# A product of ones ahead of late transposed score products, expert weights loaded apart from their tiles, and a new step order

## The diff under test

From unit 14 of attention 2 on (18 of 32 units), each of the four `B.st` steps of a unit begins with one bf16 matmul of a 128x128 block of ones by 512 columns of ones into the first of its two banks. It stands ahead of the wait for the row of maxima, and the score product that follows starts the bank anew. The weights of an expert tile become a SyncE step of their own (`S.wts`) that needs the slot table of that half but not its scatter; the tile itself still needs the scatter. At the start, ten small row loads and the `pli` load signal another semaphore, so that the first projections of attention 0 wait for `wq0` and `wk0` alone. The scheduler's weights are new, and with them the order of all engines.

```diff
-LOAD = {"PE": 2.5, "ACT": 2, "DVE": 0.8, "POOL": 2.5, "SP": 1.0}
-TRANSFER = {"S.tile": 3.1, "S.ctxT": 0.9, ...
+ALONE_FROM = 14
+LOAD = {"PE": 2.6, "ACT": 2, "DVE": 0.9, "POOL": 2.6, "SP": 1.0}
+TRANSFER = {"S.tile": 0.25, "S.wts": 2.85, "S.ctxT": 0.9, ...
-WINDOW, QUIET, BUSY = 3.413, 0.38, 0.77
+WINDOW, QUIET, BUSY = 3.413, 0.42, 0.77
-EARLIER = {"A.apply": -2, "A.exp": -18, ...
+EARLIER = {"A.apply": -41.5, "A.exp": -21.5, ...
...
-            put(("B.st", u, m), PE, 0.24, ("S.brow", u), ...
+            put(("B.st", u, m), PE, 0.24 if u < ALONE_FROM else 0.455, ("S.brow", u), ...
...
-            put(("S.tile", a), SY, 5.6, ("R.put", h), ("A.fin", B - 1), ("M.out", a - NW, FG - 1))
-            put(("X.tr", a), PE, 0.22, ("S.tile", a), tiles=[(("X.tr", a), ("X.xT", a))])
+            put(("S.wts", a), SY, 5.3, ("R.slot", h), ("A.fin", B - 1), ("M.out", a - NW, FG - 1))
+            put(("S.tile", a), SY, 3.0, ("R.put", h), ("S.wts", a - 1), ("M.out", a - NW, FG - 1))
+            put(("X.tr", a), PE, 0.22, ("S.tile", a), ("S.wts", a), tiles=[(("X.tr", a), ("X.xT", a))])
...
             for n, c in ROWS:
-                sp.dma_start(r[n][:, :], t["row_" + n].broadcast_to([P, c])).then_inc(S["w_second"], 16)
-            sp.dma_start(pli[:, :, :], ...).then_inc(S["w_second"], 16)
+                sp.dma_start(r[n][:, :], t["row_" + n].broadcast_to([P, c])).then_inc(S["w_bias"], 16)
+            sp.dma_start(pli[:, :, :], ...).then_inc(S["w_bias"], 16)
...
-            def tile_in(a):
-                h, k = divmod(a, MT)
+            def slot_free(a):
                 if a >= NW:
                     sp.wait_ge(S["W_y"], FG * (a - NW + 1))
                 else:
                     sp.wait_ge(S["A_yx"], B)
                     sp.wait_ge(S["A_y"], B)
+
+            def weights_in(a):
+                h, k = divmod(a, MT)
+                slot_free(a)
                 if k == 0:
                     sp.wait_ge(S["R_idx"], h + 1)
+                e = sp.value_load(tab[0:1, h, k:k + 1], min_val=0, max_val=NE - 1)
+                sp.dma_start(stream[:, a % NW, :], t["experts"][bass.DynSlice(e, 1)]...)\
+                  .then_inc(S[f"w_in{a % NW}"], 16)
+
+            def tile_in(a):
+                h, k = divmod(a, MT)
+                slot_free(a)
+                if k == 0:
                     sp.wait_ge(S[f"sc{h}"], 16 * 2 * HT)
-                e = sp.value_load(tab[0:1, h, k:k + 1], min_val=0, max_val=NE - 1)
                 sp.dma_start(xg[:, a % NW, :], t[f"xs{h}"][k * CHUNK:(k + 1) * CHUNK])\
-                  .then_inc(S[f"w_in{a % NW}"], 16)
-                sp.dma_start(stream[:, a % NW, :], t["experts"][bass.DynSlice(e, 1)]...)\
                   .then_inc(S[f"w_in{a % NW}"], 16)
...
                 if u == q == 0:
-                    pe.wait_ge(S["w_second"], 16 * (len(SECOND) + len(ROWS) + 1))
+                    pe.wait_ge(S["w_second"], 16 * len(SECOND))
...
             def b_exp(u, m_):
                 h = m_ // 2
                 dst = [fresh(("B.st", u, m_, c)) for c in range(2)]
+                if u >= ALONE_FROM:
+                    mm(dst[0][:, :], oneb[:, :], oneb[:, None, :].broadcast_to([P, 4, P]), start=True, stop=True,
+                       skip_group_check=True)
                 pe.wait_ge(S["T_mrow"], 16 * (u + 1))
```

More of the change, by code:

```diff
@@ L75 @@
 HOP = {"PE": 0.25, "ACT": 0.2, "DVE": 0.2, "POOL": 0.2, "SP": 0.0}
-LOAD = {"PE": 2.5, "ACT": 2, "DVE": 0.8, "POOL": 2.5, "SP": 1.0}
-TRANSFER = {"S.tile": 3.1, "S.ctxT": 0.9, "S.ctxN": 0.9, "S.mask": 0.5, "S.last": 1.4, "S.later": 3.0, "S.fill": 10.0,
+ALONE_FROM = 14
+LOAD = {"PE": 2.6, "ACT": 2, "DVE": 0.9, "POOL": 2.6, "SP": 1.0}
+TRANSFER = {"S.tile": 0.25, "S.wts": 2.85, "S.ctxT": 0.9, "S.ctxN": 0.9, "S.mask": 0.5, "S.last": 1.4, "S.later": 3.0, "S.fill": 10.0,
             "G.get": 0.5}
@@ new lines @@
+EARLIER = {"A.apply": -41.5, "A.exp": -21.5, "A.fin": -7.5, "A.hi": 20, "A.lo": -1, "A.mT": -79.5, "A.max": -6.5,
+           "A.min": -11, "A.nneg": 19.5, "A.null": 2.5, "A.nulp": 3, "A.oT": 20, "A.out": -7.5, "A.proj": 4.5,
+           "A.ps": -57.5, "A.rm": 1, "A.rr": 13.5, "A.rs": 32, "A.score": -1, "A.sel": -3, "A.stat": 34.5,
+           "A.sum": 2, "A.tr": -26, "A.turn": 3, "A.val": -0.5, "A.value": 6.5, "A.vout": -63.5, "A.xT": 59.5,
+           "A.xb": 2.5, "A.yrs": -94, "A.ysb": 20.5, "A.yst": -62, "B.exp": 2, "B.fin": 16, "B.hi": 16, "B.lo": -21,
+           "B.max": 0.5, "B.oe": -33.5, "B.on": 14, "B.ont": 2.5, "B.proj": 1.5, "B.qk": -10, "B.st": -5.5,
+           "B.take": -3, "B.tb": 3, "B.tn": 3.5, "B.turn": 1, "B.val": 1.5, "B.y": 15.5, "C.L1": -12.5, "C.L1f": -2,
+           "C.apply": 7, "C.ext": -62.5, "C.ka": 50.5, "C.kr": 4, "C.l1x": -41.5, "C.lb": 6.5, "C.lt": -132,
+           "C.rs": -3.5, "C.sh": -5.5, "C.stat": -35, "C.th": -10.5, "C.v": 3, "C.v2": -1.5, "C.v2e": -11,
+           "C.x2": 26.5, "C.xT": 3.5, "C.xb": 67, "C.xf": 25.5, "C.xk": -85, "C.xp": 40.5, "D.bd": -2.5,
+           "D.bds": -70.5, "D.dep": -1.5, "D.deps": 2, "D.eq": -7, "D.gsel": -5, "D.hps": -6.5, "D.pb": -21.5,
+           "D.pd": -1.5, "D.pdb": -22, "D.rp": -98, "D.ss": 5, "F.acc": -29, "F.h": 18.5, "F.in": -78, "F.out": 17,
+           "F.ty": -2, "F.wh": 42, "F.wl": -156.5, "F.xh": -4, "F.xl": -116.5, "G.add": 27, "G.get": 36.5,
+           "L.exp": 9, "L.fin": 48, "L.hi": -18, "L.lo": -14, "L.mTr": -9, "L.max": -6, "L.oe": 23.5, "L.on": -132.5,
+           "L.ont": -8, "L.proj": 9.5, "L.score": -1.5, "L.spr": 2, "L.st": -41, "L.take": 22, "L.tb": 2.5,
+           "L.tm": 6.5, "L.tn": -124, "L.turn": 3.5, "L.val": -7.5, "L.y": 8.5, "M.gl": 24, "M.h": -6.5,
+           "M.in": -9.5, "M.out": 5.5, "N.apply": 42.5, "N.rs": 26.5, "N.stat": -147.5, "N.tr": 0.5, "N.v3": -94.5,
+           "N.vt": 28, "N.xT": -6.5, "N.xb": -170.5, "P.bias": -297, "P.casts": 34.5, "P.comb": 1.5, "P.copy": -26,
+           "P.null": 18, "P.scale": -16.5, "P.sums": 47.5, "R.acc": -28, "R.apply": 25.5, "R.bias": 49, "R.dl": -208,
+           "R.ex": 11.5, "R.gt": 9, "R.gts": 3.5, "R.lg": 14, "R.pos": 6.5, "R.put": 64, "R.rank": -111.5,
+           "R.rs": -19.5, "R.slot": 21, "R.stat": 19.5, "R.tr": 12.5, "R.xT": 19.5, "S.bias": 206, "S.brow": 111,
+           "S.ctxN": 17.5, "S.ctxT": 220.5, "S.fill": 33.5, "S.first": 160.5, "S.fourth": -5, "S.last": 137,
+           "S.later": 77.5, "S.lrow": 145, "S.mask": 229, "S.out": -89.5, "S.second": 97, "S.store": 150,
+           "S.third": 109.5, "S.tile": 101, "S.wts": 108, "X.tr": 9.5, "X.xT": 23.5, "Y.out": 33, "late": -113}
@@ L254, in attention2 @@
             n = 4 * u + m
-            put(("B.st", u, m), PE, 0.24, ("S.brow", u), tiles=[(("B.st", u, m, c), ("B.exp", u, m, c)) for c in range(2)])
+            put(("B.st", u, m), PE, 0.24 if u < ALONE_FROM else 0.455, ("S.brow", u), tiles=[(("B.st", u, m, c), ("B.exp", u, m, c)) for c in range(2)])
             for c in range(2):
@@ L385, in loads @@
     put(("S.first",), SY, 9.0)
-    put(("S.second",), SY, 14.0)
-    put(("S.bias",), SY, 17.0)
+    put(("S.second",), SY, 12.0)
+    put(("S.bias",), SY, 19.0)
     put(("S.third",), SY, 26.0)
     put(("S.fourth",), SY, 36.0)
-    put(("P.null",), DV, 2.5, ("S.second",))
+    put(("P.null",), DV, 2.5, ("S.second",), ("S.bias",))
     put(("P.bias",), DV, 0.9, ("S.bias",), ("P.null",))
@@ L465, in longest_way_out, with streams @@
         s = of[n]
-        own = 1.0 if n[0] == "S.tile" else LOAD[s.engine] * s.us
+        own = 1.0 if n[0] in ("S.tile", "S.wts") else LOAD[s.engine] * s.us
         s.left = own + max((hop + of[after].left for after, hop in behind.get(n, ())), default=0.0)
+def streams(name):
+    return 0.76 if name[0] == "B.st" and name[1] >= ALONE_FROM else STREAMS.get(name[0], 0.9)
 def plan():
@@ L569, in plan @@
         if s.engine == PE:
-            share = STREAMS.get(s.name[0], 0.9)
+            share = streams(s.name)
             while t >= (window + 1) * WINDOW:
@@ L770, in _ @@
             for n, c in ROWS:
-                sp.dma_start(r[n][:, :], t["row_" + n].broadcast_to([P, c])).then_inc(S["w_second"], 16)
-            sp.dma_start(pli[:, :, :], t["pl"].rearrange("p (a b) -> p a b", a=2)).then_inc(S["w_second"], 16)
+                sp.dma_start(r[n][:, :], t["row_" + n].broadcast_to([P, c])).then_inc(S["w_bias"], 16)
+            sp.dma_start(pli[:, :, :], t["pl"].rearrange("p (a b) -> p a b", a=2)).then_inc(S["w_bias"], 16)
             load(BIAS, "w_bias")
@@ L801, in tile_in @@
                     sp.wait_ge(S["A_y"], B)
+            def weights_in(a):
+                h, k = divmod(a, MT)
+                slot_free(a)
                 if k == 0:
                     sp.wait_ge(S["R_idx"], h + 1)
+                e = sp.value_load(tab[0:1, h, k:k + 1], min_val=0, max_val=NE - 1)
+                sp.dma_start(stream[:, a % NW, :], t["experts"][bass.DynSlice(e, 1)].rearrange("e p f -> (e p) f"))\
+                  .then_inc(S[f"w_in{a % NW}"], 16)
[3 more added lines that the diff above has]
```

(13 more changed lines are left out.)

## What the kernel has to compute

```python
x = x + L0_xattn(layernorm(x), ctx)          # 16 heads of 64, a null key, 256 context keys   ("A")
x = x + L0_ffn(layernorm(x))                 # time-mixed gated feed-forward                  ("C")
x = x + L1_xattn(layernorm(x), ctx, ...)     # de-pooling                                     ("D")
x = x + L1_ffn(layernorm(x))
# attention 2 ("B"): 16 heads of 8 features, 256 queries by 256 keys
x = x + softmax(q @ k.T * scale) @ v @ w_proj + b_proj
# experts 2 ("R" routing, "X", "M", "Y" tiles): 8 experts, top 2
gates = top2(softmax(layernorm(x) @ router))
x = x + sum_e gates[e] * ((gelu(x @ wg[e]) * (x @ w1[e] + b1[e])) @ w2[e] + b2[e])
x = x + L3_xattn(ctx, layernorm(x), mask)    # 8 heads of 16                                  ("L")
x = x + L3_ffn(layernorm(x))                 # a shared and 8 routed experts, dense           ("F")
```

## The kernel as it stood

| what | value |
|---|---|
| time, median of 3 (lowest to highest) | 1121.55 us (1117.67 to 1123.11) |
| time of the profiled execution | 1109.53 us |
| span of that execution in the profile | 1107.7 us |
| PE busy, share of the span | 1047.2 us, 95% |
| DVE busy | 741.5 us, 67% |
| ACT busy | 643.9 us, 58% |
| POOL busy | 295.6 us, 27% |
| chain of work that ended last, PE's share | 74% |
| the same, DVE's and DMA's share | 11% and 4% |

### One profiled run, no edit

The page is one execution under the profiler, slowest core; times in us unless marked ns, Lnnn a source line. Parts: engine busy times, 40 slices in busy tenths (PEclk is TensorE's granted clock), DMA queues, the critical chain, the costliest instruction groups (busy, mean ns, idle before and its releaser), DMA issues.

```text
span 1107.7 us, 25222 instructions
## 1 busy us (share of the span) xinstructions
PE 1047.2 (95%) x8956; PEld 815.4 (74%) x8956; DVE 741.5 (67%) x1787; ACT 643.9 (58%) x1397; POOL 295.6 (27%) x384
## 2 busy tenths in 40 slices
PE   5999999999999999999999999999899998999998
PEld 4777787776877667777565555888787877778897
DVE  3766769857877667877798896453485458766342
ACT  1443454565454773644667775754447786787653
POOL 0234342322222121323221124023330007412234
PEclk8999999999999899999998996999999999999999
DMA  8600000000000000000000003689965521000000
GB/s 274 193 1 1 1 21 1 21 1 12 2 2 10 12 11 2 11 2 1 11 11 11 12 24 116 192 264 300 316 204 182 160 98 42 11 11 2 11 11 11
DMA packets 43178, 71.40 MB, mean 64 GB/s; under 512 B 6768, under 2 KB 30384, under 8 KB 42800
## 3 DMA queue, kind: packets, MB, share of 16 engines
q1 hardware_dynamic: 41008, 65.59, 18.4%
q0 software_dynamic: 2048, 4.20, 1.2%
HBM read 60.39 MB, written 9.18 MB: 63 GB/s over the span
## 4 chain that ended last, share of the span: by engine, by line
PE 74%; DVE 11%; issue 4%; DMA 4%; ACT 3%; SPq 2%; POOL 2%; POOLq 0%; ACTq 0%; DVEq 0%
PE bank L1262 6%; PE bank L1394 6%; PE bank L974 4%; PE bank L921 4%; PE bank L1166 4%; PE bank L905 4%; DVE nm_sb L1990 3%; PE bank L963 3%; PE bank L1272 3%; PE bank L1131 3%; PE bank L1016 3%; PE bank L1110 3%; PE bank L919 2%; PE bank L1151 2%; DVE raw_sb L1825 2%
## 5 line engine op out<-in xcount | busy, mean ns | idle before, releaser
L1990 DVE TENSOR_REDUCE nm_sb<-bank 128x1 fp32r<-128x512 f32 x256 | 160.1, 681 | 42.1 <-PE bank L1131 42.0
L1594 ACT ACTIVATE pb_sb<-bank 128x512 f32<-128x512 f32 x256 | 138.5, 601 | 50.8 <-PE bank L1151 50.5
L2296 POOL TENSOR_TENSOR ps_sb<-pb_sb 128x512 f32<-128x512 f32 x64 | 82.5, 1290 | 180.8 <-ACT pb_sb L1479 96.5
L2259 POOL TENSOR_SCALAR rt_sb<-mv_sb 128x2 f32<-128x2 f32 (+1 forms) x64 | 12.3, 192 | 327.0 <-DVE mv_sb L2022 118.5
L1262 PE MATMUL bank<-xgT_sb,stream_sb 128*128 128x128 f32 x736 | 93.8, 279 | 4.9 <-ACT xgT_sb L1633 4.9
L1479 ACT ACTIVATE pb_sb<-bank 128x512 f32<-128x512 f32 x128 | 69.6, 597 | 47.0 <-PE bank L963 46.3
L2111 DVE SCALAR_TENSOR_TENSOR hb_sb<-bank,stream_sb,gl_sb 128x128 f32<-128x128 f32 x184 | 54.7, 345 | 62.6 <-ACT gl_sb L1642 62.6
L1825 DVE TENSOR_REDUCE raw_sb<-bank 128x2 f32<-128x512 f32 x128 | 81.5, 683 | 22.5 <-PE bank L932 22.0
L1262 PEld LDWEIGHTS bank<-xgT_sb,stream_sb 128*128 128x128 f32 x736 | 86.4, 192 | 9.7 <-issue 4.7
L1642 ACT ACTIVATE gl_sb<-bank,stream_sb 128x128 f32<-128x128 f32 x184 | 56.5, 364 | 48.0 <-PE bank L1262 46.4
L1394 PE MATMUL bank<-fw_sb,hb_sb 128*128 128x128 f32 x576 | 77.2, 278 | 0.2 <-DVE nm_sb L2183 0.2
(11 more groups left out here) (325 smaller groups left out, 2518.5 us busy)
## 6 DMA issues: line engine op xcount, KB each, us to landing
stream_sb<-in_experts SPq DMA_DIRECT2D x46, 772.0 KB, 5.5
ctxT_sb<-in_ctxT SPq DMA_DIRECT2D x16, 256.0 KB, 2.7
slots_in<-on_sb SPq DMA_DIRECT2D x2, 1472.0 KB, 9.4
xg_sb<-slots_in SPq DMA_DIRECT2D x46, 64.0 KB, 3.4
slots_out<-yt_sb SPq DMA_DIRECT2D x46, 64.0 KB
fw_sb<-in_fw SPq DMA_DIRECT2D x6, 384.0 KB
ctxN_sb<-in_ctxN SPq DMA_DIRECT2D x8, 256.0 KB, 2.7
x_sb<-in_x SPq DMA_DIRECT2D x8, 128.0 KB, 5.9
```

What stands on the lines that cost most here:

```text
L1594: f(pb2[:, n % 3, c, :], tile(("B.st", u, m_, c))[:, :], ACT.Exp, scale=SC2).then_inc(S["B_p"], 1)
L1990: v.tensor_reduce(nm[:, u % 2, n % 2, at:at + 1], tile(("B.score", u, n, c))[:, :], AX.X, ALU.max, negate=True).then_inc(S["B_mx"], 1)
L2296: g.tensor_tensor(ps0[:, q, :, :], pb[:, :, 0, :], pb[:, :, 1, :], ALU.add).then_inc(S["L_xb"], 1)
```

## Forecast, written ahead of the run

The tensor engine was taken as the bound where the change acts, the vector engine close behind. The terms 3 - 3 - 4 - 5 made about 9 us faster: 1112 us, range 1094 to 1131.

## Timing with the edit

The kernel now needs 1.2% more time.

| | before | after |
|---|---|---|
| median of 26 runs each (lowest to highest) | 1117.47 us (1105.88 to 1127.27, and one run of 2437.61) | 1131.62 us (1120.15 to 1144.94) |
| ratio after to before, 95% interval | | 1.0121 (1.0095 to 1.0147) |
| profiled execution, time and span | 1109.53, 1107.7 us | 1124.15, 1122.4 us |
| PE busy in it | 1047.2 us | 1064.8 us |

The change made the kernel slower by 1.2%, 14 us. (The kernel before was timed again beside it, so its median differs from the 1121.55 us of the first three runs. The ratio is taken over executions in the fast state alone, and is not exactly the quotient of the two medians.) The first part of the profile's page after (busy time, share, instructions) shows that PE's idle time did not grow: it is 57.6 us of the span, against 60.5 before. PE does more.

What follows compares the result with a forecast made beforehand.

Steps and rivals of the forecast that it cites:

- The price of the ones: Attention 2, units 14 to 31: 72 products of 512 columns cost 17 us; after idle time and clock, net 3 us slower.
- Idle time: Attention 2, units 14 to 31: half of the tensor engine's 9.5 us idle, 5 us, swallows ones running ahead of the maxima.
- The clock: Attention 2, units 14 to 31: most of about 12 us of full-clock work lost comes back, 9 us.
- The start: First projection: waiting for its two weights alone, not the small row loads, returns about 3 us.
- The early weights: First expert tile: with weights already there it begins some 4 us earlier and fills attention 2's thin end, 4 us gained.
- The new order: Order of all engines: counted as 5 us faster, unread from any row.
- The way to the other side: Ones unhidden, half clock persists or moves: 17 us added, 3 returned, near 1135 us; slower by over 0.5%: 0.23.

## Review

### Why the prediction was wrong

The kernel was forecast 9 us faster and came out 14 us slower, a ratio of 1.0121 (1.0095 to 1.0147). The main cause is the 72 products of ones that were put in front of the transposed score products of attention 2. Put alone into the old kernel they made it slower by a ratio of 1.0141 (1.0043 to 1.0238), and the changed kernel without them stood at 1.002 (0.9986 to 1.0054).

- **The price of the ones: the step that failed.** The prediction took 17 us for 72 x 512 columns, let idle time swallow 5 of them and the clock return 9: net 3 us. With the ones alone in the old kernel, their stretch (176.5 us before) grew by 12.9 us. The account, in estimates from that trace: 27 us more tensor work, 12 us returned by the clock, 2.3 us taken from idle time. The columns were priced well: a second ones product behind the first added 15.1 us, 0.21 us each. But that price was read from products of one shape that follow one another, and the sum had no term for what the ones do to their neighbours, some 12 us. The score products use 32 rows of the array each, and two neighbouring steps of them can run side by side: two can take 0.52 us where one takes 0.50. A full-array product between them ends that. With 64 columns instead of 512 and the clock as in the old kernel (0.93), the stretch still held 14.1 us more tensor work, some 12 us of it beyond the columns, 0.17 us for each place. The Trainium skill, page "TensorEngine Tiling (Array Packing)", section "Tiling Modes", says that changing the tiling mode drains the engine; it gives no price. The trace fits it, with 0.11 us at the change from a ones product to the score products; that a drain makes it is not shown.
- **Idle time: wrong.** The prediction let the ones run in 5 us of idle time, since they stand ahead of a wait. PE hardly waited there: in the old kernel 0.5 us of idle time stood before the score products of this stretch, and with the ones 0.9 us before the ones and none before the score products. In all, 2.3 us of idle time went.
- **The clock: right in kind, and not enough.** Nine microseconds were expected back. With the ones alone in the old kernel the clock of their stretch went from 0.93 to 1.00, 12 us in that execution. In the new order it was 0.97, 0.92 and 0.95 in three executions with the ones (the changed kernel as it is, with four result buffers, and with the weights put back) and 0.92 in one without, so less came back there. The price was over twice what was returned even at best. And the rest of the change lost clock elsewhere: over a whole run the changed kernel's is no higher than the old one's (median 0.973 against 0.980), and without the ones it is 0.969.
- **The start: right.** Three microseconds were forecast. The first projection began 7.3 us earlier (11.60 instead of 18.94 us), and 2.6 us of that were left after 70 us. The prediction named the small row loads as the last that it waited for; the trace names the `pli` load behind them, which the change moved as well.
- **The early weights: no gain against the old kernel.** The prediction gave 4 us for a first expert tile that finds its weights loaded. But in the old kernel PE did not stand idle before that tile, and waited only 1.5 us for weights in all that followed, so there was little to win. The tile was transposed at 692.33 instead of 691.99 us. Its weights were asked for at 660.6 us instead of 684.5, but the tile itself had to wait for its scatter, whose last piece started at 685.88 instead of 680.76 us, and was asked for at 688.2 instead of 683.9 us. The ones delayed that: in the changed kernel without them the tile was asked for at 682.2 us and transposed at 687.95. In the new order the early load does spare something: with the weights put back into the tile's step PE waited 4.5 us for them. In the whole time, a ratio of 1.0124 (1.003 to 1.0218) with the weights put back, it does not show.
- **The new order: no net gain.** Five microseconds were put in without a row. The order was ahead by 7.1 us when the ones began, start included, and lost 11.3 us among the expert tiles, where a stretch of 59.2 us became 70.5, with 12.5 us of idle time instead of 5.6 and a clock of 0.88 instead of 0.97. It lost them without the ones too (72.9 us), and the ones in the old order did not (60.2 us). Four result buffers removed the longest wait there (5.0 us) and another of 5.8 us took its place, so the cause inside the order is not shown.
- **The way to the other side** was named: the ones not hidden, the half clock persisting or moving elsewhere, 1135 us. It came about in large part, and it should have had more weight, since PE was recorded as busy 157.5 of 167 us where the ones were added.

### What to carry to other kernels

Filler products that are to keep the tensor engine's clock up are paid in the engine's own time: weigh their full price, columns and what they break, against the clock lost in that stretch (here 27 us against 12), and count on hiding little of it where the engine has no idle time at that very instruction. Here a product of another shape, put between small ones that ran side by side, cost more than its own columns; such a price is read from the neighbours' group, whose busy time grew from 27.3 to 36.6 us. Before counting a gain for an early load, look in the old trace for idle time of the consumer that ends with that load; here it was 1.5 us.

### What the runs showed of the hardware that was not expected

- Put between the 32-row score products, a full-array product had a price beyond its columns, about 0.17 us for each place (12 us for 72), much the same with 512 columns as with 64.
- Eight score products of two neighbouring steps took 0.51 or 0.52 us in 12 of 24 places, four of one step 0.50 us.
- A second ones product behind the first costs 0.21 us at a clock of 0.99. The Trainium skill, page "TensorE: Matmul & The Clock Gate", section "Back-to-back issue gap", gives about 216 ns for an isolated 512-column product at full clock, which agrees, and about 131 ns for a sustained stream, which this trace does not show.
- The same kernel on the same data varies with the granted clock: 27 runs of the changed kernel go from 1120.15 us at a mean of 0.985 to 1136.09 us at 0.968, more than the difference that was to be measured. One profiled execution does not settle such a case.
